# Two matmul groups ordered by turns over their two PSUM banks, and a second row sum on ScalarE

**Profile.** One profiled execution on the slowest core, in us unless ns is written; L12 is line 12 of the kernel. 1 busy time (PEld: TensorE's weight loads), 2 busy tenths in 40 slices (PEclk: granted clock), 3 DMA queues, 4 the chain that ended last, 5 costly groups with the idle time before them and its releaser, 6 DMA issues.

```text
span 596.7 us, 6954 instructions
## 1 busy us (share of the span) xinstructions
PE 530.6 (89%) x2316; PEld 422.3 (71%) x2316; DVE 450.1 (75%) x644; ACT 367.1 (62%) x575; POOL 452.7 (76%) x265
## 2 busy tenths in 40 slices
PE   3889996967999899998999899999999895777895
PEld 1667774746888688886888688877888684555683
DVE  8999898467677967798677967787777966664476
ACT  4183552526767677676877576757768675556671
POOL 7476886796878979696968788797969666777663
PEclk9899998977999999999999999999999998999898
DMA  6524332232343333253533434233423232024122
GB/s 214 208 73 145 140 131 78 86 126 70 127 156 107 108 116 144 91 178 105 177 106 142 141 107 165 93 105 114 159 105 107 105 107 105 0 105 142 37 100 111
DMA packets 20099, 70.70 MB, mean 119 GB/s; under 512 B 2400, under 2 KB 3424, under 8 KB 15712
## 3 DMA queue, kind: packets, MB, share of 16 engines
q1 hardware_dynamic: 20064, 70.27, 33.6%
HBM read 53.48 MB, written 16.78 MB: 118 GB/s over the span
## 4 chain that ended last, share of the span: by engine, by line
PE 57%; DVE 20%; POOL 12%; issue 5%; ACT 5%; DMA 0%; DVEq 0%; POOLq 0%; ACTq 0%
PE py L366 7%; PE py L358 7%; PE py L360 6%; PE pf L403 6%; PE pf L398 6%; PE pu L338 6%; PE pu L328 6%; PE pu L333 6%; DVE pu L948 5%; POOL st_lo L750 3%; POOL g L777 3%; DVE stats L970 2%; PE pu L398 2%; PE pu L403 2%; POOL x_lo L736 2%
## 5 line engine op out<-in xcount | busy, mean ns | idle before, releaser
L548 ACT ACTIVATE g<-py 128x1024 f32<-128x1024 f32 x64 | 65.6, 1024 | 139.9 <-PE py L366 120.7
L358 PE MATMUL py<-st_hi,ct_hi 128*128 128x512 f32 x256 | 105.6, 413 | 14.9 <-ACT py L525 14.7
L777 POOL TENSOR_TENSOR g<-g,x_b 128x1024 f32<-128x1024 f32 x32 | 83.4, 2607 | 30.8 <-ACT g L548 30.8
L922 DVE TENSOR_TENSOR prod<-pu,tab 128x1024 f32<-128x1024 f32 x32 | 39.2, 1224 | 89.0 <-PE pu L338 88.7
L777 POOL TENSOR_TENSOR g<-g 128x1024 f32<-128x1024 f32 x32 | 77.7, 2428 | 34.5 <-ACT g L548 34.5
L360 PE MATMUL py<-st_hi,ct_lo 128*128 128x512 f32 x256 | 102.8, 402 | 0.0
L764 POOL TENSOR_TENSOR s_lo<-g,s_hi 128x1024 fp32r<-128x1024 f32 x32 | 76.9, 2402 | 22.0 <-ACT s_hi L566 22.0
L366 PE MATMUL py<-st_lo,ct_hi 128*128 128x512 f32 x256 | 72.5, 406 | 16.3 <-POOL st_lo L750 16.3
L333 PE MATMUL pu<-x_hi,bt_lo 128*128 128x512 f32 x256 | 81.5, 400 | 5.0 <-POOL bt_lo L724 2.6
L525 ACT ACTIVATE py<-x_b,d_sb 128x512 f32<-128x512 f32 x128 | 83.1, 683 | 3.0
L328 PE MATMUL pu<-x_hi,bt_hi 128*128 128x512 f32 x256 | 82.4, 404 | 2.2 <-ACT x_hi L503 1.4
(11 more groups left out here) (126 smaller groups left out, 964.5 us busy)
## 6 DMA issues: line engine op xcount, KB each, us to landing
x_b<-x_dram SPq DMA_DIRECT2D x32, 1024.0 KB, 5.0
x_a<-x_dram SPq DMA_DIRECT2D x32, 512.0 KB, 3.8
out_dram<-res SPq DMA_DIRECT2D x64, 256.0 KB, 2.0
g<-bt_dram SPq DMA_DIRECT2D x2, 512.0 KB, 5.7
g<-ct_dram SPq DMA_DIRECT2D x1, 1024.0 KB, 9.0
g<-wt_dram SPq DMA_DIRECT2D x1, 1024.0 KB, 9.3
par<-par_dram SPq DMA_DIRECT2D x1, 3.0 KB, 1.6
d_sb<-d_dram SPq DMA_DIRECT2D x1, 4.0 KB, 9.1
```

Source lines behind the costliest of these rows:

```text
L358: nc.tensor.matmul(py[:, k, :], ct_hi[:, 2 * d + c, P * h:P * h + P], st_hi[:, c, :], start=False, stop=False, skip_group_check=True)
L777: nc.gpsimd.tensor_tensor(total, total, other, ALU.add).then_inc(added, 1)
```

**Timings so far.**

| what | value |
|---|---|
| median time | 598.85 us |
| profiled execution: time / span of its records | 598.44 us / 596.7 us |
| mean granted PE clock | 0.971 of full |
| busy, share of span | PE 89%, POOL 76%, DVE 75%, PE weight load 71%, ACT 62% |
| chain that ended last, by engine | PE 57%, DVE 20%, POOL 12%, issue 5%, ACT 5% |
| PE idle before output products (L358), ended by the seeds (L525) | 14.7 us, 12 times |
| PE idle before low output products (L366), ended by the states' low part (L750) | 16.3 us, 7 times |
| ACT scaled sum (L561), high sum (L566), mean of one | 1138 ns, 1042 ns |

**Task.**

```
Bu = x @ B_bar.T                        # 128 complex states
xs = scan(Lambda_bar, Bu)               # along the 2048 rows
y  = gelu(real(xs @ C_tilde.T) + D * x) # fwd, and bwd on the flipped sequence
x1 = layernorm(x + y_fwd + y_bwd)
out = layernorm(x1 + x1 @ (ternary(weight) * scale).T)
layernorm(z) = (z - mean(z)) / sqrt(var(z) + 1e-5)
```

**Patch.** Within each half of the output products, and within the layer's products of a pair, successive matmuls now go to the two banks by turns; before, each bank got its run of matmuls. The waits in front of these groups now ask for both banks at once: the two seeds of the half, and all sums of the pair. ACT makes a second pass over each transposed tile, a copy with a row sum, and the variance term takes its mean from that sum instead of the mean of the final tile.

```diff
@@ y_products(n, e)
-                for k in range(2):
-                    h = 2 * e + k
-                    pe.wait_ge(seeded, HB * n + h + 1)
-                    for c in range(2):
-                        nc.tensor.matmul(py[:, k, :], ct_hi[:, 2 * d + c, P * h:P * h + P], st_hi[:, c, :],
-                                         start=False, stop=False, skip_group_check=True)
-                        nc.tensor.matmul(py[:, k, :], ct_lo[:, 2 * d + c, P * h:P * h + P], st_hi[:, c, :],
-                                         start=False, stop=False, skip_group_check=True)
+                pe.wait_ge(seeded, HB * n + 2 * e + 2)
+                for c in range(2):
+                    for ct in (ct_hi, ct_lo):
+                        for k in range(2):
+                            h = 2 * e + k
+                            nc.tensor.matmul(py[:, k, :], ct[:, 2 * d + c, P * h:P * h + P], st_hi[:, c, :],
+                                             start=False, stop=False, skip_group_check=True)
                 pe.wait_ge(st_lo_ready, n + 1)
-                for k in range(2):
-                    h = 2 * e + k
-                    for c in range(2):
+                for c in range(2):
+                    for k in range(2):
+                        h = 2 * e + k
...
@@ feed_forward(pair)
-                for k in range(2):
-                    tile = 2 * pair + k
-                    bank = feed_bank(pf, pu, pair, k)
-                    pe.wait_ge(squared, tile + 1)
...
+                pe.wait_ge(summed_up, 2 * pair + 2)
+
+                for part, ready in ((s_hi, None), (s_lo, s_lo_ready)):
+                    if ready is not None:
+                        pe.wait_ge(ready, pair + 1)
                     for h in range(HB):
...
+                        for k in range(2):
+                            mm = nc.tensor.matmul(feed_bank(pf, pu, pair, k), part[:, pair % 2, h, P * k:P * k + P],
+                                                  wc[:, h, :], start=False, stop=(part is s_lo and h == HB - 1),
+                                                  skip_group_check=True)
+                            if part is s_lo and h == HB - 1:
+                                mm.then_inc(ff_done, 1)
@@ ScalarE
-            def squares(pair):
+            def sums(pair):
                 if pair:
                     act.wait_ge(eps_ready, pair)
+                if pair >= 2:
+                    act.wait_ge(var_ready, pair - 1)
                 for k in range(2):
                     tile = 2 * pair + k
                     act.wait_ge(t_done, tile + 1)
                     nc.scalar.activation(square[:, k, :], feed_bank(pf, pu, pair, k), ACT.Square,
                                          accum_out=square_sum[:, k:k + 1]).then_inc(squared, 1)
+                    nc.scalar.activation(copied[:, k, :], feed_bank(pf, pu, pair, k), ACT.Copy,
+                                         accum_out=plain_sum[:, pair % 2, k:k + 1]).then_inc(summed_up, 1)
                 act.wait_ge(squared, 2 * pair + 2)
-                if pair >= 2:
-                    act.wait_ge(var_ready, pair - 1)
+                act.wait_ge(summed_up, 2 * pair + 2)
...
@@ VectorE, result_stats(pair)
-                V.scalar_tensor_tensor(out=mean_term[:, :], in0=mv[:, :, 0], scalar=-EPS, in1=mv[:, :, 0],
+                mean = plain_sum[:, pair % 2, :]
+                V.scalar_tensor_tensor(out=mean_term[:, :], in0=mean, scalar=-EPS / H / H, in1=mean,
                                        op0=ALU.mult, op1=ALU.mult)
```

More of the change, by code:

```diff
@@ L175, in build @@
         r = sb("r", [HB, W])
-        square = sb("square", [2, H])
+        square, copied = sb("square", [2, H]), sb("copied", [2, H])
         res = sb("res", [TB, H])
-        square_sum, eps_term = sb("square_sum", [2]), sb("eps_term", [2, 2])
+        square_sum, plain_sum, eps_term = sb("square_sum", [2]), sb("plain_sum", [2, 2]), sb("eps_term", [2, 2])
         stats = sb("stats", [2, 6])
@@ L223, in build @@
         s_hi_ready, s_lo_ready, r_ready = sem("s_hi_ready"), sem("s_lo_ready"), sem("r_ready")
-        t_done, squared, eps_ready = map(sem, ("t_done", "squared", "eps_ready"))
+        t_done, squared, summed_up, eps_ready = map(sem, ("t_done", "squared", "summed_up", "eps_ready"))
         ff_done, w_stats, w_moments, var_parts, var_ready = map(sem, (
@@ L633, in _ @@
                     x_high(splits(q), 0)
-                squares(PAIRS[q])
+                sums(PAIRS[q])
                 if splits(q):
@@ L648, in _ @@
                     final(PAIRS[q])
-            squares(PAIRS[ALONE])
+            sums(PAIRS[ALONE])
             for q in range(ALONE, END):
                 scaled(PAIRS[q + 1])
-                squares(PAIRS[q + 1])
+                sums(PAIRS[q + 1])
                 high(PAIRS[q + 1])
```

**Outcome.** New time over old: 1.034, so slower.

The changed kernel takes 619.52 us (median of four runs, 618.8 to 620.83) against 599.14 us before (four runs by then): a ratio of 1.034, 95% interval 1.032 to 1.0361. The profiled span went from 596.7 to 619.0 us, the granted PE clock from 0.971 to 0.954. The chain that ended last now holds less PE and more of the engines that PE waits for.

A forecast was written before the change was run, and what follows sets the result against it. PE was taken to set the pace (busy 89%, 57% of the chain). From 598.85 us, minus 7 (alternation), plus 7 (seeds), 3 (stall) and 4 (closing) gave about 606; predicted 605.5 us, 595 to 613 in 8 of 10 cases.

The forecast's parts named there:

- the gain of alternation: Layer's and output products: if alternating banks is the cause, 40 matmuls gain up to 6 ns each, some 7 us over 30 steps.
- The cost of the seeds: Output half 0: waiting for both seeds costs 0.35 us a step, 10 us in 30 steps, partly paid already: 7 us.
- Half a microsecond a step: Output half 0, begun at 338.75 us: waiting for both seeds starts it near 339.3, about 0.5 us later.
- The stall ahead of the layer's products: PE waits for a pair's sums, delayed by the copies: about 0.3 us in every second step, 3 us in all.
- The closing stretch: End of the kernel: ACT's loop per pair outgrows PE's 4.6 us, costing 4 us over some four pairs.
- ACT's loop with the copies: Closing stretch: sums 2.3, high part 1.04, scaled sum 1.14, transposes 0.9 reach about 5.5 us a pair.

**Why the prediction was wrong.**

The prediction was about 606 us, slower; it measured 619.52 us, slower, and outside the range of 595 to 613 us. The main cause of the loss is the wait for both seeds, ScalarE's first writes into the two banks of a half of the output products: about 12 of the 20 us. The prediction named it, but mis-sized it, and set it off against a gain that did not show.

**The loss has two parts.** Waiting for both seeds before each half of the output products costs about 12 us of the 20 (some 2%): with the output products alone put back to one bank at a time, each with its own seed, the changed kernel took 607.39 us instead of 619.52 (1.0126 instead of 1.034 of the kernel before); and the kernel before with that wait alone took 615.1 us against 599.6. The other 8 us come with the copies on ACT and with the moved wait (ACT waits for the variance of two pairs before, and the change put this wait ahead of the sums): with the output products put back, the closing stretch and what follows it were still 9.4 us longer than before, and the steady steps 1.7 us shorter. With the wait for the variance alone put back the changed kernel took 614.61 us, so about 5 us of the closing loss are due to the moved wait.

**The step that failed first: the gain of alternation, put at 7 us, did not show.** The prediction took the slightly shorter distance of the input products (0.2265 us at best, against 0.2325 us) as an effect of their going by turns between banks; it said "if", and yet put the whole 7 us into the sum. With the layer's products alone by turns the kernel took 598.89 us against 598.51 (ratio 0.9993 to 1.0028), and sixteen matmuls took 3.73 us in either order. The trace of the kernel before spoke against it: the input products were already by turns in the stretch where they took 0.23 us, nearly the distance of the other groups. What makes the later input products faster stays open.

**The cost of the seeds was mis-sized: 7 us forecast, about 12 measured.** Half a microsecond a step was right where it was read: with the change PE stood between transposes and output products 0.6 to 0.75 us longer in two steps of four, and a part of that was paid by a shorter wait ahead of the transposes, so that a round of four steps grew from 65.2 to 66.2 us: 5 us in five rounds. The clock was not in the forecast. In two steps the granted clock fell to its lower level as the half began (its first eight products took 3.3 and 3.4 us instead of 1.94), and each of these steps is 1.5 us longer than its like; that is 3 of the 8.1 us of the steady part. Whether the late seeds brought these falls about stays open: PE stood 2.0 us in all ahead of such a half in the changed kernel and 2.0 to 2.1 us in the kernel before, where the clock held in all five like steps, and with the layer's products alone by turns, with waits as before, it fell in one of five. With the wait for both seeds alone in the kernel before, a second thing came in: VectorE's scans were held longer by GpSimd: a scan of SBUF data took 2676 ns in the mean instead of 2163, while a scan of PSUM data took 1277 ns in both. In the changed kernel this did not come in, as the copies undid it (2054 ns; 2665 ns with the copies taken out). That the second seed's place on ACT is the cause, and not the wait as such, was shown by writing the two seeds ahead, in ACT's idle time: 601.91 us with the same wait for both, and a steady part no longer than before.

**The stall ahead of the layer's products, put at 3 us, was smaller than what the copies gave back.** With the output products put back, PE waited for the copies five times, 2.6 us in all, in one step of four and not in every second. In the changed kernel itself the late seeds hid most of it: these products began 0.08 to 0.23 us late in five steps, 0.9 us in all. And the later data split on ACT spread POOL's work: with the output products put back the scans of SBUF data took 1354 ns instead of 2163, and the steady part was 1.7 us shorter than before. This link from ACT's order to DVE's scan by way of POOL was not foreseen.

**The closing stretch was put at 4 us and lost 10.4.** The forecast of 5.5 us a pair for ACT's loop with the copies was good: with the wait for the variance put back a pair took 5.6 us. The change moved that wait from behind the sums to ahead of them, to keep two copies of the plain sum from being overwritten, and the prediction passed over it, which puts it at nothing without a reason. The moved wait closes a ring of variance, sums, high part and low part, in which VectorE's 128x2 mean term waits out the 2.36 us low part on GpSimd (1.75 us instead of 0.16), and a pair takes 6.57 us.

The Trainium skill, page "SBUF — State Buffer", section "Who interferes with whom", says that a VectorE instruction with two SBUF inputs contends with a GpSimd instruction that reads SBUF, and that the port pair they share is an exclusive lock, where the order of issue decides which one blocks. The trace agrees: the mean term that began at 594.20 us under a low part that ran from 593.57 ended at 595.95, 0.02 us after it.

**What did not add up.** Without the copies, but with both seeds waited for, the kernel took 617.03 us, though the closing stretch was back at 24.1 us (23.9 before): its steady part was 5 us longer than with the copies. The parts of this change act on each other through the times at which ACT, POOL and DVE meet, and the sum of the parts measured alone (15.5 and 8 us) is more than the 20 us of the whole.

**What to carry to other kernels.**

Before waits of two buffers are joined into one, ask when the second buffer is written: if it is the last thing that its engine does ahead of the consumer, the whole of that write goes onto the path, and moving the write into idle time takes most of it off again (15.5 us over the kernel before fell to 3.4 here). A wait that is moved up to protect a buffer can close a ring between engines; more copies of a tiny buffer open it (four instead of two took 4.9 us off here). Do not take a difference of 3% in the distance from start to start of matmuls for the effect of the one feature by which two groups differ, as long as one group shows both distances.

**What the runs showed of the hardware.**

- The order of two banks made no difference to fp32r matmuls of 128x512: 0.233 us from start to start one bank at a time and by turns.
- VectorE operations with two inputs in SBUF were held by GpSimd at both sizes seen: 128x2 elements took 0.16 us free and up to 2.33 us behind a low part. A scan reading SBUF took 1.35 to 2.68 us in the mean by what GpSimd did beside it; one reading PSUM stayed at 1.28 us. The hold goes both ways: additions and low parts on GpSimd stretched from 2.4 to 3.32 us beside such scans.
- About 2 us of idle in a stretch of 3 us (0.82 and 1.17 with 1.06 us of transposes between) were followed in two of five like steps of the changed kernel by the lower clock, and in the others not; in the kernel before, 1.43 to 1.55 and 0.56 us were followed by it in none of five. The windows of the changed kernel at the second fall, clock third from the end:

```profile
474.00:477.00 3.00, 1.12 (x9) 0.94 (x9) 2.94 (x3) 3.00 (x6) 2.82 (x2) 1.00 0.62 197
477.00:481.00 4.00, 4.00 (x11) 3.18 (x12) 3.93 (x5) 2.44 (x9) 0.96 (x1) 0.57 0.64 246
```

- The times of a kernel with such falls spread: with the wait for both seeds alone four runs lay between 610.48 and 618.26 us, and the lower the mean clock (0.965 down to 0.949), the longer the run.
